# Pairwise dots two samples at a time with one buffer outside PSUM, and two more on-chip picks in a recommendation tower

## What was changed

For all pairs, dots are taken two samples at a time, as the last pair did. A step's 16 products then leave 432 columns in their bank, and the whole 54 by 54 block is copied. `zs` keeps its size and holds one tile in place of two: its two halves are now the two places of a sample in its product, and the first copy of a tile waits for the store of the tile before. The copies become a work of their own, "move", with slots one later than those of the dots. Pair 6 picks all ten tables on chip; pair 7 still picks eight.

```diff
-SPARED = {6: 2, 7: 2}
+SPARED = {7: 2}
...
+MOVES = [1, 2, 3, 4, 6, 7, 8, 9]
+SOON_MOVES = [1, 1, 2, 3, 5, 6, 7, 8]
...
         between[SOON_DOTS[k] if last else SLOTS[k]].append(("dots", u, k))
+    for k in range(STEPS):
+        between[SOON_MOVES[k] if last else MOVES[k]].append(("move", u, k))
...
-    return [("dots", v, k) for k in range(STEPS)] + [
+    return [(work, v, k) for k in range(STEPS) for work in ("dots", "move")] + [
...
-        zs = sb("zs", [P, 2, NF, Q])
+        zs = sb("zs", [P, TWO, NF, Q])
...
+            first = S // TWO * COLS * (s // TWO) + NF * (s % TWO)
             if t < TILES - TPP:
-                return zs[COLS * s:COLS * s + NF, t % 2, 0:ROW, :]
-            first = S // TWO * COLS * (s // TWO) + NF * (s % TWO)
+                return zs[first:first + NF, s % TWO, 0:ROW, :]
...
-                for q in range(GQ if u == NP - 1 else 0):
+                for q in range(GQ):
                     for h in range(S // TWO):
...
-                for q in range(GQ if u < NP - 1 else 0):
-                    for s in range(S):
-                        one = xt[:, u % 2, (k * GQ + q) * S + s, :]
-                        mm = nc.tensor.matmul(ps_g[COLS * s:COLS * s + NF, k % DG, q * NF:(q + 1) * NF], one, one,
-                                              start=True, stop=True)
...
-                if g == 0 and t >= 2:
+                if g == 0 and t:
 
-                    act.wait_ge(z_stored[t % 2], (t // 2) * 16 * S)
-                nc.scalar.copy(zs[:, t % 2, :, g * GQ:(g + 1) * GQ],
-                               ps_g[:, k % DG, 0:GQ * NF].rearrange("p (q g) -> p g q", q=GQ)).then_inc(dots_moved[0], 1)
+                    act.wait_ge(z_stored[(t - 1) % 2], ((t - 1) // 2 + 1) * 16 * S)
+                nc.scalar.copy(zs[:, :, :, g * GQ:(g + 1) * GQ].rearrange("p i g q -> p (i g) q"),
+                               ps_g[:, k % DG, 0:GQ * TWO * NF].rearrange("p (q r) -> p r q", q=GQ)).then_inc(dots_moved[0], 1)
```

More of the change, by code:

```diff
@@ L625, in _ @@
             load_dense(1)
-            serve = {"table": round_table, "dense": move_dense, "pick": move_pick, "turn": move_turn, "dots": move_dots,
+            serve = {"table": round_table, "dense": move_dense, "pick": move_pick, "turn": move_turn, "move": move_dots,
                      "load_dense": load_dense, "w1": move_w1, "mlp1": move_mlp1, "mlp2": move_mlp2, "mlp3": move_mlp3}
             for work in program:
-                if work[0] in serve and not (work[0] == "dots" and work[2] % 2):
+                if work[0] in serve and not (work[0] == "move" and work[2] % 2):
                     serve[work[0]](*work[1:])
-                if work == ("dots", NP - 1, STEPS - 1):
+                if work == ("move", NP - 1, STEPS - 1):
                     store_last_z()
@@ L672, in move_dots @@
                     return
[L673 to L677, removed]
+                if g == 1 and t:
+                    dve.wait_ge(z_stored[(t - 1) % 2], ((t - 1) // 2 + 1) * 16 * S)
+                nc.vector.tensor_copy(zs[:, :, :, g * GQ:(g + 1) * GQ].rearrange("p i g q -> p (i g) q"),
+                                      ps_g[:, k % DG, 0:GQ * TWO * NF].rearrange("p (q r) -> p r q", q=GQ))\
                     .then_inc(dots_moved[1], 1)
@@ L729, in _ @@
             make_onehot(0, 0)
-            serve = {"table": split_table, "pick": next_onehot, "dots": move_dots, "w1": split_w1, "split": split_zt,
+            serve = {"table": split_table, "pick": next_onehot, "move": move_dots, "w1": split_w1, "split": split_zt,
                      "weigh": weigh_h2}
             for work in program:
-                if work[0] in serve and not (work[0] == "dots" and work[2] % 2 == 0):
+                if work[0] in serve and not (work[0] == "move" and work[2] % 2 == 0):
                     serve[work[0]](*work[1:])
```

## The computation

```python
e = jnp.stack([tbl_0[ids[:, 0]], ..., tbl_25[ids[:, 25]]], axis=1)
combined = jnp.concatenate([dense_features[:, None, :], e], axis=1)       # 27 vectors a sample
z = jnp.einsum('bfd,bgd->bfg', combined, combined)[:, iu, ju]             # the 351 pairs f < g
h = jnp.concatenate([z, r_dense_features], axis=1)
h = jnp.maximum(h @ W_top1 + b_top1, 0.0)                                 # 479 -> 512
h = jnp.maximum(h @ W_top2 + b_top2, 0.0)                                 # 512 -> 256
y = h @ W_top3
```

## Baseline

| | |
|---|---|
| median of 3 runs | 370.17 us (369.72 to 370.93) |
| the profiled execution | 369.67 us, its span 367.9 us |
| TensorE busy | 330.6 us, 90% of the span |
| TensorE weight loads busy | 301.0 us, 82% |
| VectorE busy | 251.4 us, 68% |
| GpSimd busy | 248.6 us, 68% |
| ScalarE busy | 144.0 us, 39% |
| granted TensorE clock | 0.999 of full speed |
| chain of waits | PE 80%, DVE 12%, issue 3%, ACT 3%, DMA 2% |

### Its profile

The page is one execution under the profiler, slowest core; times in us unless marked ns, Lnnn a source line. Parts: engine busy times, 40 slices in busy tenths (PEclk is TensorE's granted clock), DMA queues, the critical chain, the costliest instruction groups (busy, mean ns, idle before and its releaser), DMA issues.

```text
span 367.9 us, 13642 instructions
## 1 busy us (share of the span) xinstructions
PE 330.6 (90%) x5904; PEld 301.0 (82%) x5904; DVE 251.4 (68%) x737; ACT 144.0 (39%) x261; POOL 248.6 (68%) x266
## 2 busy tenths in 40 slices
PE   0557679998999999999999999999999989899996
PEld 0546568986889998999899998999889988799984
DVE  2899999869979458855879467855777267731320
ACT  2445444354343334423434344423534434333232
POOL 3777777777777777777777777777777777770100
PEclk9999999999999999999999999999999999999999
DMA  8999733353636235532726245532663263423600
GB/s 229 284 277 266 209 122 98 121 154 90 169 82 163 77 104 126 156 84 76 178 78 160 76 141 114 138 80 83 167 173 70 74 176 92 98 64 68 89 20 3
DMA packets 67798, 46.24 MB, mean 126 GB/s; under 512 B 52159, under 2 KB 59343, under 8 KB 67738
## 3 DMA queue, kind: packets, MB, share of 16 engines
q1 hardware_dynamic: 54156, 16.05, 20.4%
q0 software_dynamic: 8272, 16.85, 16.4%
q10 hardware_dynamic: 5310, 12.45, 10.5%
HBM read 39.58 MB, written 5.76 MB: 123 GB/s over the span
## 4 chain that ended last, share of the span: by engine, by line
PE 80%; DVE 12%; issue 3%; ACT 3%; DMA 2%; ACTq 0%; DVEq 0%
PE ps_t L424 38%; PE ps_m L484 12%; PE ps_g L463 12%; DVE onehot L653 8%; PE ps_m L497 8%; PE ps_t L438 6%; DVE table_lo L661 3%; DMA ids_b<-in_ids_rows 2%; PE ps_g L458 2%; ACT xt L554 1%; PE ps_m L505 1%; DVE w_lo L661 1%; ACT xt L565 0%; ACT w_hi L596 0%; ACT table_hi L538 0%
## 5 line engine op out<-in xcount | busy, mean ns | idle before, releaser
L399 POOL DMA_INDIRECT x<-in_tbl,idx x256 | 246.6, 963 | 82.2 <-issue 75.6
L653 DVE TENSOR_SCALAR onehot<-ids_b,row_id 125x256 fp32r<-125x256 int32 x608 | 192.3, 386 | 51.1 <-PE ps_t L424 45.3
L424 PE MATMUL ps_t<-onehot,table_lo 125*128 125x256 f32 x608 | 156.9, 296 | 27.0 <-DVE table_lo L661 12.5
L424 PE MATMUL ps_t<-onehot,table_hi 125*128 125x256 f32 x608 | 148.0, 281 | 0.5 <-issue 0.5
L424 PEld LDWEIGHTS ps_t<-onehot,table_lo 125*128 125x128 f32 x608 | 115.1, 189 | 36.9 <-issue 18.2
L424 PEld LDWEIGHTS ps_t<-onehot,table_hi 125*128 125x128 f32 x608 | 115.4, 190 | 0.2
L554 ACT COPY xt<-ps_t 128x256 f32<-128x256 f32 x80 | 54.3, 679 | 133.5 <-PE ps_t L424 130.5
L463 PEld LDWEIGHTS ps_g<-xt 128*27 128x27 f32 x3584 | 40.7, 104 | 16.7 <-issue 14.6
L463 PE MATMUL ps_g<-xt 128*27 128x27 f32 x3584 | 50.6, 192 | 3.6 <-issue 2.1
L565 ACT COPY xt<-ps_t 128x512 f32<-128x512 f32 (+1 forms) x68 | 48.1, 708 | 0.7 <-issue 0.7
L438 PE MATMUL ps_t<-ident,x 128*128 128x128 f32 x256 | 39.3, 273 | 0.0
(11 more groups left out here) (48 smaller groups left out, 195.7 us busy)
## 6 DMA issues: line engine op xcount, KB each, us to landing
ids_b<-in_ids_rows ACTq DMA_DIRECT2D x16, 640.0 KB
arrived<-in_tbl SPq DMA_DIRECT2D x12, 448.0 KB
z_scratch<-zs SPq DMA_DIRECT2D x56, 87.8 KB
x<-in_tbl,idx POOLq DMA_INDIRECT x256
arrived<-z_scratch SPq DMA_DIRECT2D x32, 58.5 KB
dn<-in_dense_cols ACTq DMA_DIRECT2D x8, 128.0 KB, 2.1
arrived<-z_scratch SPq DMA_DIRECT2D x15, 52.0 KB
arrived<-in_w_pairs SPq DMA_DIRECT2D x1, 702.0 KB
```

The source lines that it names most:

```text
L399: pool.indirect_dma_start(x[:, n % XR, i, :], None, table, bass.IndirectOffsetOnAxis(ap=idx[:, v * TPP + tl, f:f + 1], axis=0))\
L424: mm = nc.tensor.matmul(ps_t[:, n % 2, 0:CW], tables[k][part][:, c * D:(c + 1) * D], onehot[0:VP, onehot_place(pn, c), :], start=(c == 0 a ...
L653: last = nc.vector.tensor_scalar(onehot[0:VP, onehot_place(pn, c), :], ids_k, row_id[0:VP, c:c + 1], None, ALU.is_equal)
```

## A guess before measuring

The prediction took TensorE to bound the kernel where the change acts. From 370.2 us it took 5 for dots, added 3.5 for picks and took 1.5 for moves: about 367, predicted as 367.0 us, range 362.5 to 371.5.

## Measured

Change in run time: +1.1%.

The changed kernel takes 374.61 us (median of 6 runs, 373.74 to 375.56) against 370.24 us (6 runs, 369.72 to 371.44) on the same chips: ratio 1.0108, 95% interval 1.0083 to 1.0133, so 4.4 us slower. The profiled execution took 375.28 us, its span 373.5 us; the granted TensorE clock was 1.0 of full speed.

A forecast was written before the change was run, and what follows sets the result against it.

The forecast's parts named there:

- The steps then win about 0.08 to 0.10 us, times 56: 5 us less.: Interleaved dots on TensorE: two-sample steps at 0.82 us each, the last pair's price, replace one-sample steps at 0.90.
- The 0.90 that it took for a step before the change: One-sample dots over 56 steps: 0.97 us busy and idle, less 0.07 overlap with the next work.
- The gaps: Idle in TensorE's one-sample dots, 3.6 us over 56 steps, ending in "issue"; taken for tiny instructions running dry.
- The picks, 3.5 us forecast: Pair 6 on TensorE: two more picks cost 4.0 us, four fewer transposes give back 0.5; net 3.5 more.
- the forecast dismissed GpSimd: TensorE's waits between 64 and 332 us: GpSimd's indirect gathers never show, so only TensorE's instruction stream was priced.
- The moves, 1.5 us less forecast: Later copies on ScalarE and VectorE: they stall less on dots, so perhaps 1.5 us of TensorE's waits goes.
- 0 to 1 us for the buffer: Single buffer outside PSUM: each tile's first copy waits for the previous tile's store, counted as 0 to 1 us.
- The way to slower that was named: Issue gaps stay, or store waits delay copies releasing TensorE's banks; dots win nothing, picks still cost: about 374 us.

## Review

### Why the prediction was wrong

**Main cause.** The change was slower by 4.4 us because the two-sample products saved nothing on TensorE, and so nothing paid for what came with them: two more picks, a single buffer, and a last copy one slot later. Between works of other kinds, a step of 16 two-sample products takes 0.94 us; 56 steps with one sample a product had taken 52.4 us, 0.94 in the mean, and took 53.2 after. A kernel with all of the change but the product (one sample a product, one buffer, ten picks, later copies) took 374.0 us, ratio 1.0066; the whole change, 1.0108. In the profiled executions, which differ by 5.6 us, the dots cost 0.8 us more, the picks and transposes 1.8, and waits at the first and second layers 3.1.

**The step that failed: "The steps then win about 0.08 to 0.10 us, times 56: 5 us less."** It took the price of a step from the last pair, 8 steps in 6.54 us or 0.82 each. Those 8 follow one another and pay for the change from and to other work once; a step between picks and transposes pays it each time, and it costs 0.14 us (0.94 alone, 0.80 as the second of two). Over 56 steps the 0.12 us between 0.82 and 0.94 is 6.7 us, the whole gain and more. (The 0.90 that it took for a step before the change was low too: they took 0.94.) With 24 of the steps put directly behind another one the dots did fall by 4.0 us. The Trainium skill (TensorEngine Tiling (Array Packing), Tiling Modes) says that a change of the tiling mode drains TensorE. A step writes strips of 64 columns between works that use all 128, so such a change lies at each of its ends, where the trace has the 0.14 us; but no run told it from the semaphore waits at the same places.

**The gaps did go.** The forecast took the dear one-sample steps (0.66 to 1.93 us) for a stream of tiny instructions that runs dry. With half as many instructions the step did become steady, though no run shows that the number of instructions was the reason. But the products became dearer: the streamed columns of a step are the same (64 records of 27, or 32 of 54, two records a product), and the fastest steps took 10.5 ns a record before (0.67 us for 64) and 25 ns a record after (0.80 for 32, behind another step).

**The picks, 3.5 us forecast.** Undoing them in the changed kernel won 2.4 us (give or take 1.3), so there the size was about right. But the forecast dismissed GpSimd, since TensorE never waited for its gathers. That had only just been so: the gathers run back to back, 256 of them at about 1.25 us to 330.3 us, and the last transposes begin at 332.8. With the later copies alone TensorE ran 3 us ahead, waited 4.9 us for gathered rows in pair 7, and the kernel took 373.6 us; there the same two picks, which spare four gathers, won 3.0 us (give or take 1.6). They cost where TensorE is the slower one and win where GpSimd is.

**The moves, 1.5 us less forecast, and 0 to 1 us for the buffer.** With the later copies alone TensorE's waits for one-hots fell from 2.5 to 0.3 us, so for these waits the forecast held. The single buffer brought the waits back: with one sample a product they are 0.3 us with two tiles in the buffer and 3.0 with one, and in the whole change, which has one, 2.2. ScalarE stood before a tile's first copy until the store was done; the weights that VectorE needed came behind, and the one-hots behind these. The single buffer also cost 1.1 us at one first layer by the trace. By time, with one sample a product, going from two tiles to one cost 2.7 us (give or take 1.7): this term was too small. And one of the later copies, the last of pair 6, came to stand at the head of the chain of waits in the tail (the last pair's dots and the layers behind them): it ended at 334.5 us, and the first layer behind began 1.9 us late. With this copy alone moved back one slot, the chain of the tail is TensorE alone again, and the stretch from the start of the last dots to the end takes 34.2 us, as before the change, in place of 36.0; by time that is 1.0 us less (give or take 1.6).

The way to slower that was named, 374 us with the dots winning nothing and the picks still costing, is what happened in size. Of its two reasons, gaps that stay did not happen; waits for stores that hold up copies did, but at 1.1 us of a first layer and in the one-hots, and they are not why the dots won nothing. How the 4.4 us divide between the product, the buffer and the last copy stays open within about 1.5 us each, since their effects overlap and runs of one kernel differ by 2 to 5 us.

### What to carry to other kernels

Take the price of a small step from where it will stand: a run of equal steps hides the cost of changing to one and away from it, here 0.14 of 0.94 us. An engine that nobody waits for may still be a bound in waiting: add up its work from first to last and compare its end with that of the engine it feeds, before counting on either becoming faster. When an engine is made to wait for a store, follow what stands behind in its list: here other work than the dots, two engines on, waited for it. When copies are put later in a list of works, look at the last one on its own, for no later work covers it.

### What the runs showed of the hardware that was not expected

Products of 27 columns in four strips of 32 took 10.5 ns a record in the fastest steps (64 in 0.67 us). Products of 54 columns in two strips of 64 took 25 ns a record in the mean: their records start in twos, 7 ns apart, with such a two every 50 ns. Packing more into a product did not make the stream of columns shorter or faster.

A dots step also serves as cover. With a step behind it, a transpose gave TensorE to the next work after 0.53 us; without, after 0.92 us, since the pick waited for ScalarE's copy of 0.67 us. Taking 20 such covers away cost 8.0 us, more than twice the 3.4 us that 24 changes between works had saved.
